# A two-layer decoder kernel: the first attention's mask bias built by one VectorE instruction in the front instead of two in the first scan

**Trace summary.** The page is one execution under the profiler, slowest core; times in us unless marked ns, Lnnn a source line. Parts: engine busy times, 40 slices in busy tenths (PEclk is TensorE's granted clock), DMA queues, the critical chain, the costliest instruction groups (busy, mean ns, idle before and its releaser), DMA issues.

```text
span 165.6 us, 3637 instructions; the slowest of 8 cores (164.4 to 165.6 us)
## 1 busy us (share of the span) xinstructions
PE 147.5 (89%) x1393; PEld 116.6 (70%) x1393; DVE 123.6 (75%) x339; ACT 75.2 (45%) x202; POOL 39.0 (24%) x57
## 2 busy tenths in 40 slices
PE   6977898897898898999999989999899899899992
PEld 2555665784574674988996679685668679698992
DVE  3248799997999998699966998796887665364751
ACT  3283999447796880234431071270155144352400
POOL 6200366550697376202003001002100200100000
PEclk9999999999999999999999999999999999999999
DMA  4799999997100000000000000000000000000001
GB/s 96 206 330 267 324 340 346 365 336 265 44 0 0 4 2 0 4 0 0 2 4 0 4 0 4 0 2 4 0 2 4 0 0 4 0 0 0 4 0 32
DMA packets 2195, 12.40 MB, mean 75 GB/s; under 512 B 377, under 2 KB 1026, under 8 KB 1666
## 3 DMA queue, kind: packets, MB, share of 16 engines
q1 hardware_dynamic: 2032, 12.14, 23.0%
q10 hardware_dynamic: 146, 0.03, 0.1%
HBM read 12.04 MB, written 0.13 MB: 74 GB/s over the span
## 4 chain that ended last, share of the span: by engine, by line
issue 24%; PE 23%; DVE 15%; POOL 2%; ACT 1%; POOLq 0%; DVEq 0%
PE ps L481 22%; DVE swept L1049 3%; POOL rstd L946 2%; DVE xn L1024 1%; DVE ps L1041 1%; PE ps L663 1%; DVE x_res L1236 1%; DVE scores L1162 1%; DVE row_max L1114 1%; DVE scores L1117 1%; DVE row_max L1161 1%; DVE V L1095 1%; DVE stats L1017 1%; DVE late L1143 1%; PE ps L495 1%
## 5 line engine op out<-in xcount | busy, mean ns | idle before, releaser
L481 PE MATMUL ps<-xT,pack_moe 128*128 128x128 f32 x256 | 34.4, 279 | 0.5 <-ACT xT L815 0.4
L481 PEld LDWEIGHTS ps<-xT,pack_moe 128*128 128x128 f32 x256 | 30.8, 192 | 3.3 <-issue 3.1
L969 POOL TENSOR_TENSOR swept<-swept,c_copy 128x512 f32<-128x512 f32 x14 | 17.8, 1272 | 24.2 <-DVE swept L1049 24.2
L946 POOL TENSOR_TENSOR rstd<-var_eps,half 128x1 f32<-128x1 f32 x12 | 6.6, 549 | 65.9 <-DVE var_eps L1019 65.9
L837 ACT ACTIVATE decay<-late,pack_mamba 128x128 f32<-128x128 f32 x64 | 20.3, 395 | 2.2 <-DVE late L1072 2.2
L1049 DVE TENSOR_TENSOR_SCAN swept<-decay,ps 128x512 f32<-128x512 f32 x16 | 19.5, 1220 | 2.0 <-ACT decay L837 0.8
L1236 DVE SCALAR_TENSOR_TENSOR x_res<-ps,gate,x_res 128x128 f32<-128x128 f32 x32 | 11.0, 347 | 9.1 <-PE ps L481 8.5
L481 PE MATMUL ps<-warm 128*128 128x512 bf16 x51 | 15.8, 429 | 1.2 <-DVE warm L1245 1.2
L481 PE MATMUL ps<-swept,ident 128*128 128x256 f32 x54 | 15.1, 397 | 0.9 <-POOL swept L972 0.5
L815 ACT COPY xT<-ps 128x128 f32<-128x128 f32 x12 | 3.2, 266 | 27.1 <-PE ps L495 27.1
L481 PE MATMUL ps<-pack_moe,swept 128*128 128x128 f32 x96 | 13.8, 279 | 0.9 <-DVE x_res L1236 0.9
(11 more groups left out here) (164 smaller groups left out, 259.4 us busy)
## 6 DMA issues: line engine op xcount, KB each, us to landing
pack_moe<-in_moe SPq DMA_DIRECT2D x1, 4120.0 KB, 36.9
pack_moe<-in_moe SPq DMA_DIRECT2D x1, 3076.0 KB, 25.8
pack_attn<-in_attn SPq DMA_DIRECT2D x1, 1088.0 KB, 15.2
pack_keys<-in_keys SPq DMA_DIRECT2D x1, 1024.0 KB, 12.2
pack_attn<-in_attn SPq DMA_DIRECT2D x1, 514.0 KB, 26.3
pack_front<-in_steps SPq DMA_DIRECT2D x1, 512.0 KB, 8.1
pack_attnx<-in_attnx SPq DMA_DIRECT2D x1, 385.0 KB, 15.5
pack_shape<-in_shape SPq DMA_DIRECT2D x1, 326.0 KB, 12.0
```

Of the source, the lines that this page charges most:

```text
L481: return pe.matmul(out_ap, lhsT, rhs, start=start, stop=stop)
L946: pool.tensor_tensor(rstd[:, t:t + 1], var_eps[:, t:t + 1], half[:, t:t + 1], ALU.pow).then_inc(rstd_ready[t], 1)
L969: pool.tensor_tensor(weighed[:, s % RING], state[:, s % RING], c_rows, ALU.mult).then_inc(hc_done[t], 1)
```

**Old kernel.**

- time, median of 3 runs: 168.51 us (167.99 to 169.57)
- span of the profiled execution, slowest core: 165.6 us
- spans of the 8 cores: 164.4 to 165.6 us
- granted TensorE clock, all cores: 1.000
- TensorE busy: 147.5 us (89%), x1393
- VectorE busy: 123.6 us (75%), x339
- ScalarE busy: 75.2 us (45%), x202
- GpSimd busy: 39.0 us (24%), x57

**Task.**

```python
x = x + mamba(layernorm(x))                        # scan over 64 positions, 16 states
x = x + attention0(layernorm(x), ctx, mask)        # 16 heads of 64
x = x + experts0(layernorm(x))                     # top 2 of 8, SiLU gated
x = x + attention1(layernorm(x))                   # 16 heads of 8, rotary, causal
x = x + cross_attention(layernorm(x), ctx, ctx)    # 16 heads of 8, causal
x = x + experts1(layernorm(x))                     # top 2 of 8, ReLU
# in attention0:
neg = -jnp.finfo(dots.dtype).max
dots = jnp.where(mask[:, None, None, :], dots, neg)
dots = jnp.where(causal[None, None, :, :], neg, dots)
attn = jax.nn.softmax(dots, axis=-1)
```

**Change tried.** The causal constant becomes 0 or -1 in place of 0 or the lowest float. One VectorE instruction in the front computes the bias as the lower of (mask - 1) and the causal constant, so that it holds 0 or -1, and the identity by which TensorE multiplies it now carries the largest bf16 number. The two instructions in the scan and the bf16 cast of the causal constant are gone. The mask load gets a semaphore of its own. The cast of `turn16` moves from VectorE's `mix` to GpSimd, after its first two roots and ahead of its work in the scan. The vector order's first turn is one step shorter.

```diff
--- before.py
+++ after.py
@@ -74,7 +74,7 @@
     k = np.zeros((P, K_SCAN), np.float32)
     i = (np.arange(P) % S)[:, None]
     j = np.arange(S)[None, :]
-    k[:, K_CAUSAL:K_SEL] = np.where(j > i, np.float32(NEG), np.float32(0))
+    k[:, K_CAUSAL:K_SEL] = np.where(j > i, np.float32(-1), np.float32(0))
     k[:, K_SEL:] = np.arange(P)[:, None] % (2 * N) == np.arange(2 * N)[None, :]
     return k
 
@@ -159,8 +159,6 @@
         if t == 0 and s == STEPS - 1:
             steps += [("keys0", t, 0), ("keys0", t, 1)]
         steps.append(("add", t, s))
-        if t == 0 and s == STEPS // 2:
-            steps.append(("masks", t))
     return steps
 
 
@@ -202,7 +200,7 @@
     "gpsimd": (
         5, 1, 4, 3, 1, 2, 1, 1, 1, 3, 4, 3, 1, 3, 3, 2, 1, 2, 1, 2),
     "vector": (
-        9, 2, 2, 1, 3, 1, 1, 3, 6, 3, 1, 2, 4, 1, 1, 3, 6, 5, 3, 1, 11, 4, 2, 1, 2, 4, 1, 2,
+        8, 2, 2, 1, 3, 1, 1, 3, 6, 3, 1, 2, 4, 1, 1, 3, 6, 5, 3, 1, 11, 4, 2, 1, 2, 4, 1, 2,
         2, 1, 1, 4, 2, 5, 1, 2, 1, 1, 2, 4, 3, 1, 2, 1, 1, 2, 5, 2, 2, 1, 1, 9, 1, 4, 1, 1,
         1, 3, 1, 3, 1, 2),
 }
@@ -322,7 +320,7 @@
 
         a_exp = sb("a_exp", [P, NC, N])
         sel = sb("sel", [96, 2 * N], BF16)
-        ident16 = sb("ident16", [P, P], BF16)
+        far16 = sb("far16", [P, P], BF16)
         turn16 = sb("turn16", [P, P + 2 * S], BF16)
         early = sb("early", [P, 4, NC, T])
         u_conv, w_step, rows_of_dt, dt_e = (early[:, i] for i in range(4))
@@ -340,7 +338,6 @@
 
 
         mask_in, bias0 = sb("mask_in", [P, T], U8), sb("bias0", [P, T], BF16)
-        causal16 = sb("causal16", [P, S], BF16)
         QT, KT = (sb(n, [P, HP, T]) for n in ("QT", "KT"))
 
         OT0 = early.rearrange("p k c t -> p (k c t)").rearrange("p (h t) -> p h t", h=HP)
@@ -374,7 +371,7 @@
 
 
         loaded = {n: signal(f"{n}_loaded") for n in PACKS}
-        x_loaded, ctx_loaded, b_dt_loaded, b2_loaded, x_stored = signals("x_loaded ctx_loaded b_dt_loaded b2_loaded x_stored")
+        x_loaded, ctx_loaded, b_dt_loaded, mask_loaded, b2_loaded, x_stored = signals("x_loaded ctx_loaded b_dt_loaded mask_loaded b2_loaded x_stored")
 
         var_ready, rstd_ready, xn_ready, xnT_done, xT_ready, biased = by_stream("var_ready rstd_ready xn_ready xnT_done xT_ready biased")
 
@@ -555,7 +552,7 @@
 
             def keys0(t, j):
                 if j == 0:
-                    pe.wait_ge(loaded["keys0"], 32)
+                    pe.wait_ge(loaded["keys0"], 16)
                     pe.wait_ge(ctxT_ready, 1)
                 if t == 1:
                     pe.wait_ge(gate_ready, 1)
@@ -644,7 +641,7 @@
                 pe.wait_ge(q0_ready[t], j + 1)
                 pe.wait_ge(kv0_ready[t], (2, 4)[j])
                 pe.wait_ge(bias0_ready, 1)
-                mm(at(t, j), ident16[:], bias0[:, cols(t)].unsqueeze(1).to_broadcast([P, HP // 2, P]), stop=False)
+                mm(at(t, j), far16[:], bias0[:, cols(t)].unsqueeze(1).to_broadcast([P, HP // 2, P]), stop=False)
                 for i, h in enumerate(pairs(j)):
                     for s in range(2):
                         g = 2 * t + s
@@ -920,7 +917,7 @@
 
             act.preload_act_table_set("silu_and_others")
             act.dma_start(b_dt, a["b_dt"]).then_inc(b_dt_loaded, 16)
-            act.dma_start(mask_in[:], a["mask"].partition_broadcast(P)).then_inc(loaded["keys0"], 16)
+            act.dma_start(mask_in[:], a["mask"].partition_broadcast(P)).then_inc(mask_loaded, 16)
             for t in range(STREAMS):
                 norm(t, 0)
             act.wait_ge(loaded["w_in"], 16)
@@ -998,6 +995,8 @@
             pool.wait_ge(ones_set, ONES)
             for t in range(STREAMS):
                 stats_root(t, 0)
+            pool.wait_ge(loaded["shape"], 16)
+            pool.tensor_copy(turn16[:], kc[:, K_TURN:K_COS]).then_inc(const_ready, 1)
             run("gpsimd", {"context": context, "stats": stats_root, "norm": norm, "weigh": weigh, "sum0": sum0})
 
         @block.vector
@@ -1103,9 +1102,6 @@
                 dve.tensor_tensor(y, y, gate_act[:, :, cols(t)], ALU.mult).then_inc(yg_ready[t], 1)
 
             def mix(t):
-                if t == 0:
-                    dve.wait_ge(loaded["shape"], 16)
-                    dve.tensor_copy(turn16[:], kc[:, K_TURN:K_COS]).then_inc(const_ready, 1)
                 dve.wait_ge(mamba_done[t], 1)
                 link(dve.tensor_tensor(x_mix[:, t, :], x_in[:, t, :], at(t, 2, D), ALU.add))
 
@@ -1235,11 +1231,10 @@
                     dve.wait_ge(acc_done[t], m * E + e)
                 dve.scalar_tensor_tensor(x_res[:, t, :], at(t, 3, D), gate[:, t, e:e + 1], x_res[:, t, :], ALU.mult, ALU.add).then_inc(acc_done[t], 1)
 
-            def masks(t):
-                dve.wait_ge(loaded["keys0"], 32)
-                link(dve.tensor_scalar(bias0[:], mask_in[:], -NEG, NEG, ALU.mult, ALU.add))
-                b3 = bias0[:].rearrange("p (b j) -> p b j", b=GB)
-                dve.tensor_tensor(b3, b3, causal16[:].unsqueeze(1).to_broadcast([P, GB, S]), ALU.min).then_inc(bias0_ready, 1)
+            def masks():
+                dve.wait_ge(mask_loaded, 16)
+                dve.scalar_tensor_tensor(bias0[:].rearrange("p (b j) -> p b j", b=GB), mask_in[:].rearrange("p (b j) -> p b j", b=GB), 1.0,
+                                         k_scan[:, K_CAUSAL:K_SEL].unsqueeze(1).to_broadcast([P, GB, S]), ALU.subtract, ALU.min).then_inc(bias0_ready, 1)
 
 
             dve.memset(warm[:], 0.0).then_inc(warm_ready, 1)
@@ -1249,20 +1244,20 @@
             for t in range(STREAMS):
                 norm(t, 0)
             dve.wait_ge(ones_set, IDENT)
-            dve.tensor_copy(ident16[:], ident)
+            dve.tensor_scalar(far16[:], ident, -NEG, None, ALU.mult)
             for c in range(NC):
                 dve.wait_ge(conv_mid, c + 1)
                 u = u_conv[:, c, :].rearrange("p (b t) -> p b t", b=GB)
                 raw = ps[:, 2 + c, 0:T].rearrange("p (b t) -> p b t", b=GB)
                 link(dve.scalar_tensor_tensor(u[:, :, 1:S], raw[:, :, 0:S - 1], w_conv[:, c, 0:1], u[:, :, 1:S], ALU.mult, ALU.add))
                 dve.scalar_tensor_tensor(u[:, :, 0:S - 1], raw[:, :, 1:S], w_conv[:, c, 2:3], u[:, :, 0:S - 1], ALU.mult, ALU.add).then_inc(conv_done, 1)
+            dve.wait_ge(loaded["mamba"], 16)
+            masks()
             dve.wait_ge(inproj_done, 4)
             dve.tensor_copy(w_step.rearrange("p c t -> p (c t)"), bank(7)).then_inc(wstep_ready, 1)
-            dve.wait_ge(loaded["mamba"], 16)
             dve.tensor_copy(sel[:], k_scan[0:96, K_SEL:])
-            link(dve.tensor_copy(causal16[:], k_scan[:, K_CAUSAL:K_SEL]))
             dve.wait_ge(u_ready, NC)
-            run("vector", {"steps": steps_of, "scan": scan_step, "weigh_last": weigh_last, "masks": masks, "context": context, "gate_y": gate_y, "mix": mix, "stats": stats_of, "norm": norm, "max0": max0,
+            run("vector", {"steps": steps_of, "scan": scan_step, "weigh_last": weigh_last, "context": context, "gate_y": gate_y, "mix": mix, "stats": stats_of, "norm": norm, "max0": max0,
                  "shift0": shift0, "sum0": sum0, "out0": out0, "rotate": rotate, "max1": max1, "scale_out": scale_out, "out1": out1,
                  "route": route, "gates": gates, "act": act_of_expert, "expert_bias": expert_bias, "down": down})
```

**After the run.** Run time went down by 1.0%.

| | before | after |
|---|---|---|
| time, median of 6 runs | 169.0 us (167.99 to 169.89) | 166.96 us (165.93 to 167.72) |
| ratio | | 0.9897, 95% interval 0.9854 to 0.9939 |
| span of the profiled execution, slowest core | 165.6 us | 165.4 us |
| spans of the 8 cores | 164.4 to 165.6 us | 162.9 to 165.4 us |
| granted TensorE clock | 1.000 on all cores | 0.988 on core 4, 0.999 or 1.000 on the others |

The account below looks back on a forecast made before the run. VectorE was taken to set the pace in the kernel's first half. The terms summed as -1.5 - 0.1 + 0.2 = -1.4 us, so 168.5 - 1.4 = 167.1 us, with a range of 166.3 to 168.3 us.

Parts of the forecast that it names:

- The wait for GpSimd: First stream's scan: most of the second mask instruction's 1.27 us on VectorE is waiting for GpSimd's 1.26 us product.
- The term of the two mask instructions: First stream's scan on VectorE: from 27.40 us to the next product at 28.89 us, together they cost 1.49 us.
- The causal cast: Small cast of the causal constant on VectorE: dropping it gives at most 0.1 us.
- What less slack would keep back: With the scan earlier, GpSimd's key widening and TensorE's spreading have less slack, which may keep back 0.1 to 0.3 us.
- The turn cast: Cast leaving VectorE's mix: it was followed by 0.66 us of waiting for TensorE, so its removal gives nothing.
- The new work's cost: Single replacement instruction in VectorE's front, before the step-weight copy: roughly half a microsecond, hidden in 2.21 us of idle time.
- the slower outcome of about 170 us: Shape constants land after the scan begins, GpSimd's products run about 1.5 us late; slower by over 1% had chance 0.05.

**Why the prediction was right.**

**The main cause.** The kernel got faster, from 169.0 to 166.96 us at a ratio of 0.9897 (0.9854 to 0.9939), because VectorE no longer waits about 1 us for GpSimd in the first scan. There the second mask instruction, the minimum of two tiles that both lie in SBUF, came just after GpSimd had begun a 1.26 us product, and took 1.27 us. With only that GpSimd product cut to 4 of 128 tokens, the mask instruction took 0.29 us, and the stretch from the start of VectorE's first scan instruction to the end, averaged over the cores, fell from 147.48 to 146.47 us. The whole change brought it to 146.08 us. So 1.01 of the 1.40 us is the wait, and 0.39 us the mask work's own time. The starts of the fifth and the sixth scan, between which the mask work stood, say the same: they lay 3.40 us apart before, 2.42 us with the product cut, and 2.04 us after the whole change. That makes 1.36 us where the stretch gives 1.40 us; the 0.04 us between them is near what spans read to 0.1 us can resolve, and wasn't followed further.

The Trainium skill says, in "SBUF — State Buffer", section "Who interferes with whom", that a VectorE instruction with two SBUF inputs contends with a GpSimd instruction that reads SBUF, and that whichever comes second is blocked until the first is through. The traces agree: the mask instruction took 1.27 us behind GpSimd's product and ended 0.15 us after it, and it took 0.29 us without it. An all-bf16 mode isn't needed for the wait: with an f32 constant for one of the inputs the instruction still ended after GpSimd's product, and took 1.41 us.

**The wait for GpSimd.** The prediction read most of the 1.27 us as waiting for GpSimd, from the two timelines alone. That was right.

**The term of the two mask instructions.** It was given as 1.49 us, from the first one's start to the start of the next product on VectorE. It measured 1.36 us (3.40 us from the fifth to the sixth scan before, 2.04 us after). The term was too large by 0.13 us, because the next product cannot start where the first mask instruction did. After a scan that starts at 27.47 us the product starts at 28.73 us, 1.26 us later, while the mask instruction had started 27.40 - 26.26 = 1.14 us after its scan. In the program the product waits for that scan's end, and the mask instruction doesn't.

**The causal cast.** At most 0.1 us was expected for dropping it. Nothing came. It stood ahead of a wait for ScalarE's step rates, and that wait grew: on core 0 the instruction that takes up those rates now follows 0.42 us of idle time, where 0.21 us stood before. From the copy of the step weights to the first scan it was 5.68 us before (12.39 to 18.07 us on the slowest core), and is 5.68 us on core 0 after (11.21 to 16.89 us); on no core after is it shorter.

**What less slack would keep back.** The prediction took off 0.1 to 0.3 us for GpSimd's key widening and TensorE's spreading. Nothing was kept back: from the sixth scan to the mix's sum 10.33 us passed before (29.66 to 39.99 us) and 10.33 us after (29.51 to 39.84 us). GpSimd did lose the slack. Its sixth product stood right behind the key widening, where it had followed 1.09 us of idle time before, and began 0.19 us later after that step's scan; VectorE didn't wait for it. So 1.5 us for the two mask instructions, 0.1 us for the causal cast and 0.2 us kept back measured 1.36, 0 and 0 us. The three errors cancelled, -1.36 us in place of -1.4 us, and that is luck.

**The turn cast.** It was expected to be worth nothing, since VectorE then waited 0.66 us for TensorE. It was: with the cast put back on VectorE, and nothing else changed, the stretch was 146.08 us, the same as without it, and the wait 0.66 us in place of 0.87 us.

**The new work's cost.** Half a microsecond, hidden in the front, was expected. The new mask instruction took 0.42 us, and on every core VectorE still sat idle for 0.75 us or more behind it. On GpSimd the cast fitted in the gap, 1.70 us before the first product on the core where the constants came last, at 17.44 us. So the slower outcome of about 170 us, constants that land after the scan has begun, did not come.

**What was not seen.** Leaving the scan was treated as the way to save it all. One instruction in the old place would have brought most of it: it began ahead of GpSimd's product, took 0.40 us, and the stretch was 146.29 us, 1.19 of the 1.40 us. The same section of "SBUF — State Buffer" in the Trainium skill says that the order of issue decides which of the two is blocked. The trace agrees on which of the two took longer: here it was GpSimd's product, 1.37 us and not 1.27 us. It grew by only 0.10 us, less than the 0.24 us for which the two lay over each other.

**The time beside the trace.** The ratio is worth 169.0 x 0.0103 = 1.74 us, with an interval of 1.0 to 2.5 us, and the stretch accounts for 1.40 us, inside it. The other 0.3 us isn't explained and can't be told from the spread of the fronts: the spans of all eight cores average 165.45 us over 23 executions before and 163.99 us over 6 after, 1.46 us less.

**How close it came.** The 167.1 us lie 0.14 us from the 166.96 us measured, and that is closer than the forecast gain was. It was reckoned from 168.5 us, while the kernel before took 169.0 us in the six runs, and 1.4 us of gain stand against 1.74 us. By the chances, a change within 1% was held more likely (0.68) than a faster kernel by over 1% (0.27). It came out at 1.03%, and its interval reaches from 0.6% to 1.5%, to both sides of that border.

**What to carry to other kernels.**

Where VectorE and GpSimd run at the same time, put their starts beside each other in the timeline. A VectorE instruction with two inputs in SBUF that takes several times as long there as elsewhere (here 1.27 us against 0.29 us), and ends with GpSimd's, may be waiting. Here it became cheap both by starting before GpSimd's and by moving to where GpSimd was idle. Price the removal of work from consecutive starts with and without it, and look for the wait that will take up what is saved: both small casts taken off VectorE here only lengthened a wait for another engine. When the slowest core's span hardly moves, compare a stretch that begins after the loads have come in, on all cores.

**What the runs showed that was not expected.**

- One execution's eight cores begin the first scan up to 2.4 us apart (16.89 to 19.29 us), more than the change is worth. On the latest, TensorE's granted clock averaged 0.63 from 10 to 14 us, a mix of its levels of 2.4 GHz (1.00) and 1.2 GHz; it had waited 1.29 us for the step weights before 10.35 us, and its eight products with them took 3.14 us, against 1.99 us at the full clock. Another late core, at 19.22 us, had the full clock in that stretch. What made that one late wasn't tried.
- GpSimd's cast of 128x256 from f32 to bf16 took 0.40 us, where VectorE needed 0.28 us for the same cast. On two of the eight cores it took 0.49 and 0.57 us. On a third, a VectorE cast of 32x128 that ran beside it took 0.44 us where it takes 0.22 us on the others. That third core is the one with the low clock, and its way from the step-weight copy to the first scan was 5.76 us, 0.08 us longer than on the others; how much of it is the cast's isn't told apart.
- An instruction of 0.40 us put into VectorE's chain right behind a scan added only 0.19 us: it began 1.14 us after the scan's start, where the product that waits for the scan began 1.26 us after it.
